# Two linear-attention layers on one core: smaller units at both ends, stacked masks, divided keys and weight folds moved

### Which function is being tuned?

```python
xn = layernorm(x) * g1 + b1
q, k, v = xn @ Wq + bq, xn @ Wk + bk, xn @ Wv + bv
# layer 0: k = -inf and v = 0 where the mask is 1; layer 1: k -= 1e6 * (1 - mask), v *= mask
q = softmax(q, over the features of a head)
k = softmax(k, over the tokens)
attn = einsum('bhse,bhsd->bhed', k, v)
y = einsum('bhtd,bhed->bhte', q, attn)
scale, shift = split(silu(cond) @ W_emb + b_emb)
h = (layernorm(y) * g2 + b2) * (1 + scale) + shift
x = x + silu(h) @ W_out + b_out
```

### What does the change do?

- Each layer has nine units in place of eight: layer 0 begins with two units of two sequences, layer 1 ends with two units of two. There are 18 units.
- The mask rows, their zeroing on ScalarE and their transfers are gone. One tile for each layer holds the masks of all sequences, one partition each (three for each sequence in layer 1), and a column of ones at the sequence's partitions, broadcast, picks a row by a product for each sequence.
- For units 14 to 17 the keys are not divided on GpSimd; their sums divide the rows of attn in the head-mask step on VectorE, one instruction for each sequence.
- Units 16 and 17 have their y normalized on VectorE.
- Layer 0's weights are folded in two parts, query and key first, value after. The shift column is broadcast in place of a tile made from it. The output weights are a transfer of their own. The output bias comes from a broadcast transfer and not from a product.
- The FiLM columns of both layers are computed together; a small exponential stands first on ScalarE.
- The written order of calls is new on every engine; its lists are left out below.

```diff
-UNITS = [(l, f, G) for l in (0, 1) for f in range(0, NSEQ, G)]
+SIZES = ((2, 2) + (4,) * 7, (4,) * 7 + (2, 2))
+UNITS = [(l, sum(SIZES[l][:i]), n) for l in (0, 1) for i, n in enumerate(SIZES[l])]
 NU = len(UNITS)
 FIRST = [min(u for u in range(NU) if UNITS[u][0] == l) for l in (0, 1)]
 
-MASK_ROWS = (2, 3)
+ELSEWHERE = {"yadj": {"dve": (16, 17)}, "z": {"dve": (16, 17)}}
+
+KEYS_ON_POOL = 14
+
+DEEP = 2
...
+        pick = sb("pick", [128, NSEQ], BF16)
+        mask_stack = [sb(f"mask_stack{l}", [128, T], BF16) for l in (0, 1)]
...
-            def load_mask_rows(l, first):
-                sp.wait_ge(R["mask_parts"], l + 1)
-                sp.wait_ge(RL["mask_zero"][l], 2)
-                for r in range(MASK_ROWS[l]):
-                    sp.dma_start(mask_rows[l][r:r + 1, :], mparts[:, first + r, :]
-                                 ).then_inc(mrow_in[l], 16)
-
-            load_x(0)
-            sp.dma_start(w_raw[:, 0], weights[:, 0]).then_inc(w_in[0], 16)
-            load_x(1)
-            sp.dma_start(cond_sb[:, :], cond).then_inc(cond_in, 16)
-            load_x(2)
-            load_mask_rows(0, 0)
-            sp.dma_start(w_emb[:, :, :, :], emb_w).then_inc(emb_in, 16)
-            sp.dma_start(w_raw[:, 1], weights[:, 1]).then_inc(w_in[1], 16)
-            for u in range(3, FIRST[1]):
-                load_x(u)
-            load_mask_rows(1, 2)
-            for u in range(FIRST[1], NU):
+            def load_w(l):
+                sp.dma_start(w_raw[:, l, 0:3], weights[:, l, 0:3]).then_inc(w_in[l], 16)
+
+            def load_w_out(l):
+                sp.dma_start(w_raw[:, l, 3], weights[:, l, 3]).then_inc(wout_in[l], 16)
+
+            def store(u):
                 wait(sp, "res", u + 1)
                 sp.dma_start(rows(out, u), slots(u)).then_inc(S["dout"], 16)
+
+            load_x(0)
+            load_w(0)
+            load_x(1)
+            load_x(2)
+            sp.dma_start(bias_row[0:1, 1], bias_of(1)).then_inc(brow_in[1], 16)
+            sp.dma_start(cond_sb[:, :], cond).then_inc(cond_in, 16)
+            for p in range(3):
+                sp.dma_start(mask1_f[32 * p:32 * p + 32, :], mask1.rearrange("b t one -> b (t one)")
+                             ).then_inc(mask_in[1], 16)
+            load_x(3)
...
+            def picks():
+                dve.wait_ge(R["ident"], 1)
+                nc.vector.tensor_reduce(pick[:, :], ident[:, :].rearrange("r (p b) -> r b p", b=NSEQ), AX.X, ALU.max
+                                        ).then_inc(R["pick"], 1)
...
-            def fold_weights(l):
-                ps = y_bank[0] if l == 0 else b_out
-                dve.wait_ge(RL["fold_ps"][l], 1)
-                nc.vector.scalar_tensor_tensor(out=flat(w_fold[:, l]), in0=flat(w_raw[:, l, 0:3]), scalar=vec(l, V_G1),
-                                               in1=ps[:, 0:384], op0=ALU.mult, op1=ALU.add
+                both = vec_cols[:, :].rearrange("c (l v) -> c l v", l=2)
+                step(nc.vector.tensor_tensor(shift_sub[:, :], both[:, :, V_B1], both[:, :, V_G1], ALU.subtract))
+                nc.vector.tensor_scalar(shift_col[:, :], shift_sub[:, :], 1.0 / 128, 1.0, ALU.mult, ALU.mult
+                                        ).then_inc(R["shift"], 1)
+                nc.vector.tensor_scalar(half_cols[:, :, :], both[:, :, V_G2:V_B2 + 1], 0.5, 1.0, ALU.mult, ALU.mult
+                                        ).then_inc(R["shift"], 1)
+                dve.wait_ge(R["shift"], 2)
+
+            def fold_weights(l, parts):
+                dve.wait_ge(RL["fold_ps"][l], 2 if parts == VV else 1)
+                nc.vector.scalar_tensor_tensor(out=flat(w_fold[:, l, parts]), in0=flat(w_raw[:, l, parts]),
+                                               scalar=vec(l, V_G1), in1=fold_of(l, parts), op0=ALU.mult, op1=ALU.add
                                                ).then_inc(RL["w_fold"][l], 1)
...
             def mask_parts_0():
-                dve.wait_ge(mask_in, 32)
-                nc.vector.tensor_scalar(mparts[:, 0, :], mask0_i[:, :], 1, -3.0e38, ALU.is_equal, ALU.mult)
-                step(nc.vector.tensor_scalar(valid_raw[:, :], mask0_i[:, :], 1, 1.0, ALU.not_equal, ALU.mult))
-                step(nc.vector.tensor_reduce(n_valid[:, 0:1], valid_raw[:, :], AX.X, ALU.add))
-                step(nc.vector.reciprocal(n_valid[:, 1:2], n_valid[:, 0:1]))
-                step(nc.vector.tensor_scalar(n_valid[:, 2:3], n_valid[:, 1:2], 0.0, 1.0, ALU.mult, ALU.mult))
-
-                nc.vector.tensor_scalar(mparts[:, 1, :], valid_raw[:, :], 0.0, n_valid[:, 2:3], ALU.mult, ALU.add
-                                        ).then_inc(R["mask_parts"], 1)
+
+                dve.wait_ge(mask_in[0], 16)
+                nc.vector.tensor_scalar(mask_stack[0][0:NSEQ, :], mask0_i[:, :], 1, -3.0e38, ALU.is_equal, ALU.mult
+                                        ).then_inc(RL["mask"][0], 1)
+                nc.vector.tensor_scalar(valid_raw[:, :], mask0_i[:, :], 1, 1.0, ALU.not_equal, ALU.mult
+                                        ).then_inc(R["valid_raw"], 1)
...
+            def y_adjust_dve(u):
+                p, n = u % 2, UNITS[u][2]
+                wait(dve, "ystat", u + 1)
+                wait(dve, "yrstd", u - 1)
+                nc.vector.tensor_scalar(y_adj[p][:, 1, 0:n], y_stat[p][:, 0:n, 1], EPS, 1.0, ALU.add, ALU.mult
+                                        ).then_inc(S["yadj_dve"], 1)
+
+            def y_norm_dve(u):
+                p, n = u % 2, UNITS[u][2]
+                wait(dve, "yrstd", u + 1)
+                wait(dve, "ystat", u + 1)
+                wait(dve, "zt", u + 1 - DEEP)
+                for i in range(n):
+                    last = nc.vector.tensor_scalar(yn[u % DEEP][:, i, :], y_sb[p][:, one(i)], y_stat[p][:, i, 0:1],
+                                                   y_rstd[p][:, i:i + 1], ALU.subtract, ALU.mult)
+                last.then_inc(S["z_dve"], 1)
...
-                nc.vector.tensor_tensor(attn[l][u % 2][:, 0:n, 0:128], by_seq(wide(b_kv, u)),
-                                        same_head[l][:, :].unsqueeze(1).broadcast_to([128, n, 128]),
-                                        ALU.mult).then_inc(S["at"], 1)
+                if u < KEYS_ON_POOL:
+                    nc.vector.tensor_tensor(attn[l][u % 2][:, 0:n, 0:128], by_seq(wide(b_kv, u)),
+                                            same_head[l][:, :].unsqueeze(1).broadcast_to([128, n, 128]),
+                                            ALU.mult).then_inc(S["at"], 1)
+                else:
+
+                    wait(dve, "krsum", u + 1)
+                    for i in range(n):
+                        last = nc.vector.scalar_tensor_tensor(
+                            out=attn[l][u % 2][:, i, 0:128], in0=b_kv[:, one(i)], scalar=k_rsum[u % 2][:, i:i + 1],
+                            in1=same_head[l][:, :], op0=ALU.mult, op1=ALU.mult)
+                    last.then_inc(S["at"], 1)
...
-            def zero_masks(l, half):
+            act.dma_start(mask0_i[:, :], mask0).then_inc(mask_in[0], 16)
+
+            def first_table():
+
                 act.wait_ge(R["ones"], 1)
-                part = mask_rows[l][:, half * 2048:half * 2048 + 2048]
-                nc.scalar.activation(part.rearrange("r (m c) -> r m c", c=512),
-                                     ones[:, :].unsqueeze(1).broadcast_to([128, 4, 512]), ACT.Copy, scale=0.0
-                                     ).then_inc(RL["mask_zero"][l], 1)
+                nc.scalar.activation(table_in[:, :], ones[0:1, 0:8], ACT.Exp).then_inc(R["table"], 1)
...
+            def fold_bias(l):
+
+                pe.wait_ge(brow_in[l], 16)
+                pe.wait_ge(R["consts"], 1)
                 if l == 1:
-                    for k in (0, 1):
-                        pe.wait_ge(RL["film"][k], 1)
-                    pe.wait_ge(R["valid_cols"], 1)
-                mm(ps[:, 384:512], ones[0:1, 0:128], bias_row[0:1, l, 384:512], start=True, stop=True)
-                mm(ps[:, 0:384], frac_row[0:1, :], bias_row[0:1, l, 0:384], start=True, stop=False)
+                    pe.wait_ge(R["film"], 1)
+                for parts in ((QK, VV) if l == 0 else (QKV,)):
+                    mm(fold_of(l, parts), frac_row[0:1, :], bias_row[0:1, l, cols_of(parts)], start=True, stop=False)
+
+            def fold_shift(l, parts):
+
                 pe.wait_ge(w_in[l], 16)
-                pe.wait_ge(RL["shift"][l], 1)
-                mm(ps[:, 0:384], shift_rep[:, l, :], flat(w_raw[:, l, 0:3]), start=False, stop=True
-                   ).then_inc(RL["fold_ps"][l], 1)
+                pe.wait_ge(R["shift"], 1)
+                mm(fold_of(l, parts), shift_col[:, l:l + 1].broadcast_to([128, 128]),
+                   flat(w_raw[:, l, parts]), start=False, stop=True).then_inc(RL["fold_ps"][l], 1)
...
-                    pe.wait_ge(mrow_in[l], 16 * MASK_ROWS[l])
+                    pe.wait_ge(R["pick"], 1)
+                    pe.wait_ge(R["consts"], 2)
```

(72 more changed lines are left out.)

344 lines of the change are left out of this document (180 added, 164 removed).

### What did one profiled run look like?

How to read it: one execution, slowest core, us unless ns; L and a number is a source line. 1 busy time by engine, 2 the same in 40 slices (tenths; PEclk the granted TensorE clock), 3 DMA queues, 4 the chain that set the end, 5 groups by cost and what they waited for, 6 DMA issues and landing times.

```text
span 143.9 us, 3845 instructions
## 1 busy us (share of the span) xinstructions
PE 129.9 (90%) x1085; PEld 104.9 (73%) x1085; DVE 123.4 (86%) x446; ACT 113.0 (78%) x384; POOL 120.8 (84%) x246
## 2 busy tenths in 40 slices
PE   6997699999999999999999799999998999795560
PEld 2335487779788877979788697887887888694450
DVE  3796699999999999999999889999995978968531
ACT  1954779989778987999789699999797989837630
POOL 7397589999999999999999999999999992994500
PEclk9999999999999999999999999999999999999999
DMA  4507910000000000000000000000000220202242
GB/s 146 167 5 247 301 41 2 2 0 0 5 7 2 5 0 0 7 0 0 2 0 5 2 0 7 0 2 0 5 0 0 75 77 0 75 5 73 75 139 79
DMA packets 9319, 5.61 MB, mean 39 GB/s; under 512 B 604, under 2 KB 8912, under 8 KB 9298
## 3 DMA queue, kind: packets, MB, share of 16 engines
q1 hardware_dynamic: 9168, 5.32, 12.4%
q10 hardware_dynamic: 130, 0.05, 0.1%
HBM read 3.23 MB, written 2.10 MB: 37 GB/s over the span
## 4 chain that ended last, share of the span: by engine, by line
POOL 46%; PE 15%; DVE 13%; issue 12%; DMA 6%; ACT 2%; SPq 2%; POOLq 0%; DVEq 0%; ACTq 0%
POOL yn L258 14%; POOL ekn_t L267 11%; POOL xn L242 8%; POOL y_rstd L250 7%; POOL x_rstd L234 6%; DMA xs<-in_x_dram 6%; PE b_out L831 3%; DVE y_sums L479 2%; DVE h_t L448 2%; DVE x_sums L393 1%; DVE y_sb L469 1%; DVE xl_t L417 1%; PE b_y L806 1%; PE b_kv L792 1%; ACT mask_rows L545 1%
## 5 line engine op out<-in xcount | busy, mean ns | idle before, releaser
L258 POOL TENSOR_SCALAR yn<-y_sb,y_adj,y_rstd 128x128 f32<-128x128 f32 x64 | 29.5, 474 | 1.4
L596 ACT ACTIVATE u_t<-b_v,film_b,film_a 128x128 f32<-128x128 f32 x64 | 24.1, 464 | 7.3 <-PE b_v L814 7.2
L242 POOL TENSOR_SCALAR xn<-xs,x_adj,x_rstd 128x128 f32<-128x128 f32 x64 | 28.6, 460 | 1.3
L267 POOL TENSOR_SCALAR ekn_t<-ek_t,k_rsum 128x128 f32<-128x128 f32 x64 | 24.0, 392 | 5.3 <-DVE k_rsum L455 5.2
L605 ACT ACTIVATE ek_t<-b_k,k_nmax 128x128 f32<-128x128 f32 x64 | 22.8, 382 | 0.9 <-DVE k_nmax L434 0.8
L234 POOL TENSOR_TENSOR x_rstd<-x_adj,neg_half 128x4 f32<-128x4 f32 x16 | 17.2, 1076 | 2.9 <-ACT x_adj L553 2.7
L806 PE MATMUL b_y<-attn,eq_t 128*128 128x144 f32 (+1 forms) x128 | 18.4, 287 | 0.0
L250 POOL TENSOR_TENSOR y_rstd<-y_adj,neg_half 128x4 f32<-128x4 f32 x16 | 16.5, 1033 | 2.1 <-ACT y_adj L553 2.1
L831 PEld LDWEIGHTS b_out<-w_raw,h_t 128*128 128x128 f32 x128 | 16.8, 192 | 0.5
L831 PE MATMUL b_out<-w_raw,h_t 128*128 128x128 f32 x128 | 16.9, 275 | 0.0
L806 PEld LDWEIGHTS b_y<-attn,eq_t 128*128 128x128 f32 x128 | 16.5, 190 | 0.4
(11 more groups left out here) (130 smaller groups left out, 360.6 us busy)
## 6 DMA issues: line engine op xcount, KB each, us to landing
xs<-in_x_dram SPq DMA_DIRECT2D x8, 256.0 KB, 5.1
out_dram<-xs SPq DMA_DIRECT2D x8, 256.0 KB, 2.3
w_raw<-in_weights_dram SPq DMA_DIRECT2D x2, 256.0 KB, 3.8
w_emb<-in_emb_w_dram SPq DMA_DIRECT2D x1, 512.0 KB, 3.9
mask_rows<-mparts SPq DMA_DIRECT2D x5, 8.0 KB, 1.8
cond_sb<-in_cond_dram SPq DMA_DIRECT2D x1, 32.0 KB, 3.7
vec_rows<-in_vectors_dram ACTq DMA_DIRECT2D x1, 10.0 KB
bias_row<-in_vectors_dram ACTq DMA_DIRECT2D x1, 4.0 KB
```

The source lines that it names most:

```text
L242: last = nc.gpsimd.tensor_scalar(xn[p][:, i, :], slots(u)[:, i, :], x_adj[p][:, 0, i:i + 1], x_rstd[p][:, i:i + 1], ALU.add, ALU.mult)
L258: last = nc.gpsimd.tensor_scalar(yn[p][:, i, :], y_sb[p][:, one(i)], y_adj[p][:, 0, i:i + 1], y_rstd[p][:, i:i + 1], ALU.add, ALU.mult)
L267: last = nc.gpsimd.tensor_scalar(ekn_t[p][:, one(i)], ek_t[p][:, one(i)], k_rsum[p][:, i:i + 1], 1.0, ALU.mult, ALU.mult)
L596: last = nc.scalar.activation(u_t[u % 2][:, one(i)], b_v[:, one(i)], ACT.Identity, bias=film_b[:, col:col + 1], scale=film_a[:, col:col + 1])
```

### How long did it take before?

| what | before |
|---|---|
| median of 3 runs | 146.85 us (145.35 to 146.9) |
| the profiled execution's own time | 145.65 us |
| its span in the trace | 143.9 us |
| TensorE busy | 129.9 us, 90% of the span |
| VectorE busy | 123.4 us, 86% |
| ScalarE busy | 113.0 us, 78% |
| GpSimd busy | 120.8 us, 84% |

### What was expected?

Between start-up and drain GpSimd and VectorE were taken to bound the kernel together. The terms -2.4 - 1.9 - 2.8 + 2.0 = -5.1 us took 146.85 to 141.8 us, range 138.5 to 145.8 us.

### Faster or slower?

The kernel after takes 140.68 us (median, 140.39 to 140.77), the kernel before 146.85 us (145.35 to 146.9): ratio 0.96, 95% interval 0.9537 to 0.9662, faster. The profiled executions lie 5.0 us apart (145.65 and 140.66 us), and their spans 5.1 us (143.9 and 138.8 us). The traces explain those 5.1 us. The rest of the 6.2 us between the medians is that the profiled execution of before was one of its faster ones. Some executions of a kernel fall in a slower state; the ratios leave these out and the medians do not, so a ratio can differ from the quotient of its medians.

A forecast was written before the change was run, and what follows sets the result against it.

The forecast's parts named there:

- the drain: End of the kernel: about eight four-sequence steps of the last unit's chain, halved for a two-sequence unit, give -2.8 us.
- GpSimd's work: GpSimd's powers, key divisions and y normalizations together: +4.2, -4.7 and -1.9 us, net -2.4 us.
- four more powers: On GpSimd, two more units bring two x and two y powers, 2 x 1.08 + 2 x 1.03 = +4.2 us.
- The keys: On GpSimd, twelve sequences of the last four units lose their key division, 12 x 0.39 = -4.7 us.
- the y normalizations: Four y normalizations move from GpSimd to VectorE, 4 x 0.47 = -1.9 us.
- The start: Start-up: 1.81 us zeroing before the second unit's x adjustment and row transfers go, first unit needs half the data; -1.9 us.
- VectorE's added work: On VectorE, full in the middle: about twelve more instructions for each of two units, attn products, four normalizations; +2 us.
- The rival: More hand-overs stall VectorE and GpSimd 0.3 us at 36 unit stages, 10.8 less 7.1 us: 150.5 us; slower chance 0.07.

The follow-up runs named there:

- the old kernel with the stacked mask alone and its waits mended: Kernel before with only the stacked mask tile put in, layer 0's tile no longer waiting for layer 1's mask: 147.49 us, ratio 1.0051.

### Why was the prediction right, and where its steps were not?

The forecast was 141.8 us with a range of 138.5 to 145.8; 140.68 us was measured. The mechanism was right at the end of the kernel. Elsewhere steps missed, and that the sum came near is in part luck: the drain brought 1.3 us more than forecast and a feared cost of 2 us did not show, while 1.9 and 2.4 us were counted for two parts that brought nothing when put into the old kernel alone.

**The main cause.** The kernel is faster mainly because its last unit has two sequences in place of four: from the start of the last y scale (VectorE's multiplication of y by the reciprocal query sums) to the end of the last residual it takes 7.22 us where it took 11.27, 4.05 of the 5.1 us of span. With the last two units merged into one of four, everything else kept, the last y scale still started at 129.1 us (129.3 in the fast kernel), the chain behind it took 11.57 us, and the kernel 146.03 us in place of 140.68; beside it the old kernel took 146.45 us, so almost nothing of the gain was left. Another 0.6 us is that the last y scale starts earlier (129.30 against 129.93 us), and about 0.4 us that less comes after the last residual (2.3 against 2.7 us of span), where the last store is 128 KB and not 256 KB.

The small last unit could not have done this by itself in the new kernel. It brings one unit more, and it is GpSimd's relief that lets the last y scale start no later than before all the same: with that relief taken out, and VectorE's reciprocals moved to fit, it started at 136.3 us and the kernel took 147.6 us, as slow as the old one. Some of that is still misfit of the calls, as GpSimd stood 4.5 us waiting for reciprocals.

**The drain, -2.8 us forecast.** The mechanism was right, about eight steps of half the width; the size was too small, 4.05 us measured. The forecast took every step at 0.7 us; steps that are done for each sequence are longer, such as the film step (ScalarE's scale and shift of y) with 1.51 us for four and 0.82 us for two.

**GpSimd's work, -2.4 us forecast.** It fell by 4.5 us (120.83 to 116.29). The mis-sized term is the +4.2 us for four more powers: they cost 0.7 us in all. The forecast added two full powers of each kind, but in each kind two of four sequences (1.01 to 1.08 us each) are replaced by four of two (0.70 to 0.72 us each), and the trace has the remaining wide x powers at 1.01 us where they took 1.08. The keys gave -4.9 us where 4.7 were forecast, the y normalizations -0.6 in place of -1.9 us, as the other sixty took 494 ns each and not 474. But the step from work to time missed: put into the old kernel alone, with its old order, this relief gave 148.2 us against 146.5, although GpSimd did 6.6 us less, because the normalization moved to VectorE stood in the chain at the end (13.1 us from the last y scale to the last residual, where it was 11.3). Taken out of the new kernel, with VectorE's reciprocals moved to fit, it cost 6.9 us. The relief is needed by the new order, and is no gain that could be added to another.

**The start, -1.9 us forecast for the zeroing of mask rows.** This step failed. The second unit's x adjustment did not stand behind the zeroing: in the old kernel's trace the zeroing ends at 8.6 us and the adjustment starts at 9.51 us, after 0.90 us of waiting for VectorE's statistics. The zeroing was on the chain because SyncE's row transfers, and the x loads queued behind them, waited for it. The stacked mask alone in the old kernel, which has neither zeroing nor row transfers, was no faster (147.5 us against 145.8, ratio 1.005): the wait of 1.34 us for the fourth unit's x was gone, but the first k maximum started 1.4 us later, with TensorE's filler products in front of the first transposes until 11.3 us and its products at half the speed. With zeroings, row transfers and their waits put back in the new order, the first k maximum was no later (11.9 against 12.4 us), but the fifth unit's x was issued at 10.35 us in place of 6.99 and the kernel took 151.1 us. So what costs at the start is the held-back load and not layer 0's zeroing. By that trace the load and the half clock after it make 6.3 of the 10.4 us, and 4.3 come where layer 1's zeroings, which the forecast left out, stand among the key exponentials. The first unit's half size counts for something in the new order: with the first two units merged the kernel took 143.2 us, 2.5 us more, and the delay of 2.2 to 2.6 us ran parallel from 20 sequences to the end. Against the old kernel no such lead is left late: the k maxima of 60 sequences end at 111.2 us in the old and at 111.1 us in the new one.

**VectorE's added work, +2 us forecast.** It is busy 1.5 us more. That did not lengthen the kernel, since after 100 us it has 5.7 us of idle time in place of 12.2.

**The rival, 150.5 us by 0.3 us lost at each hand-over.** It did not come: from 60 to 80 us VectorE is busy 19.44 of 20 us and GpSimd 19.47, as before (19.75 and 19.45). But its thought, that a fixed order can turn a change into waits, is what three runs showed: the relief undone with the calls left in place (158.9 us, 147.6 once four of VectorE's calls were moved), the last units merged at the second one's places (150.0 us, 146.0 at the first one's), and the relief alone in the old order (148.2 us).

**What stays open.** The costs of the parts taken out of the new order (6.9, 5.3 and 2.5 us for relief, small last units, small first units) add up to 14.7 us, more than the 6.2 us that the whole change brings, so they are no shares of it, and each can still hold misfit. The new order with all old parts, the old order with small units, and the two-part fold by itself were not run; so how much of the gain the new order of calls makes is not shown.

### What carries over to other kernels?

- With several engines in fixed lists, price a part of a change by the time at which the last unit starts and the time from there to the end. Halving the last unit took 4 us off the second number (11.57 to 7.22 us in two traces whose first number is the same), but only with the relief in place did the first number stay where it was.
- Taking 6.6 us of work off a full engine was worth nothing here (148.2 against 146.5 us) while the lists of the other engines were written for the old load; undoing the same part in an order fitted to it overstates its worth (18 us, 6.9 once one other engine's calls were moved).
- With VectorE and GpSimd 97% full in the middle, a delay collected by about 40 us reached the end undiminished in the new order (2.5 and 10.4 us); so keep transfers that must wait out of the way of the first loads.
- Before pricing a piece on the chain, look at what comes after it there. The zeroing looked as if it held up the x adjustment; the piece after it was a transfer on another queue.

### What did the runs show of the hardware that was not expected?

TensorE's half clock followed a long wait, and not every wait. With the mask rows' cost put back TensorE stood idle for 3.15 us until 17.4 us, the granted clock read 0.50 from 19 to 24 us, the lower of its two levels (1.2 GHz), and 512-column products came every 0.43 us in place of 0.22 (the run's timeline):

```profile
22.16 0.63 PE L846 MATMUL b_k<-xh_t,w_lo 128*128 128x512 f16 x1
22.59 0.63 PE L848 MATMUL b_k<-mask_stack,pick 128*128 128x128 bf16 x4
23.02 0.63 PE L851 MATMUL b_k<-xl_t,w_hi 128*128 128x512 f16 x1
```

The Trainium skill, "TensorE: Matmul & The Clock Gate", section "Wait — 56ns, not 53.3ns?", gives 426.7 ns from start to start for 512 columns cold and 215.7 ns warm; the trace agrees. In the old kernel TensorE stood idle for 1.29 us until 17.3 us, and its k products at 18.0 to 18.6 us came every 0.21 to 0.22 us.

Less plain is the old kernel with the stacked mask alone and its waits mended. There the k products at 13.49, 13.91 and 14.34 us are 0.42 and 0.43 us apart while the granted clock read 1.00:

```profile
14.00:15.00 1.00, 1.00 (x7) 0.72 (x6) 1.00 (x4) 0.61 (x3) 0.48 (x1) 1.00 0.00 0
```

The spacing of the products is the measured fact; the column does not show it here, and no run tells why.

On GpSimd most powers of 128x2 elements took 0.70 us and most of 128x4 took 1.01 us, so two more columns cost 0.31 us and an estimate of the fixed part, 0.70 less 0.31, is 0.4 us.
